# A macaron block (FFN, selective scan, FFN): softplus without VectorE, small norm factors on GpSimd, a third convolution buffer, the last half of y taken from the accumulator

## The diff under test

Softplus of chunks 1 to 7 has no VectorE instruction left: w - 1 becomes an Identity with bias -1 on ScalarE, the subtraction of e goes to GpSimd, max(x,0) becomes a Relu on ScalarE and the last addition goes to GpSimd. In chunk 0 the two VectorE instructions stay, and one subtraction goes from GpSimd to VectorE. The factors of the layernorms and of the RMS norms of the x-projection go from VectorE to GpSimd (the scaling of the rank part to ScalarE). The convolution takes turns over three buffers in place of two (the third is `th[0]`). In the last chunk the second half of y is read from `acc` and makes no round through DRAM.

```diff
         def normalise(free, ln_out, s, c, t_mv):
-            t = L.op("dve", lambda e: e.tensor_scalar(ve[:, :], mv[:, :, 1], EPS, None, ALU.add), t_mv, n=16)
-            t = L.op("pool", lambda e: e.tensor_tensor(rs[:, :], ve[:, :], mhalf[:, 0:4], ALU.pow), t, t_half, n=900)
-            t = L.op("dve", lambda e: e.scalar_tensor_tensor(
-                nb[:, :], mv[:, :, 0], -1.0, rs[:, :], ALU.mult, ALU.mult), t, n=4)
+            L.op("pool", lambda e: e.tensor_scalar(nb[:, :], mv[:, :, 0], -1.0, 0.0, ALU.mult, ALU.add), t_mv,
+                 *free.get("nb", ()), n=16)
+            t = L.op("pool", lambda e: e.tensor_scalar(ve[:, :], mv[:, :, 1], 1.0, EPS, ALU.mult, ALU.add), t_mv, n=16)
+            t = L.op("pool", lambda e: e.tensor_tensor(rs[:, :], ve[:, :], mhalf[:, 0:4], ALU.pow), t, t_half, n=400)
+            t = L.op("pool", lambda e: e.tensor_tensor(nb[:, :], nb[:, :], rs[:, :], ALU.mult), t, n=16)
...
+                a_buf = aa[:, 0, :], aa[:, 1, :], th[:, 0, :]
+                a_key = ("aa", 0), ("aa", 1), ("th", 0)
...
-                    r = i % 2
+                    r, a = i % 2, a_buf[i % 3]
...
             def x_proj(c, t_hi, t_lo, late):
-                t1 = L.op("dve", ... rr[:, :, 0:1] ...)
-                t2 = L.op("dve", ... rr[:, :, 1:3] ...)
+                t1 = L.op("pool", ... rr[:, :, 0:1] ...)
+                t2 = L.op("pool", ... rr[:, :, 1:3] ...)
...
                 for tt in range(4):
-                    L.op("dve", ... ssb[:, tt, 0:R] * rr ...)
-                    L.op("dve", ... bn[:, tt, 0:N] = ssb * rr * lnw ...)
-                    t_ct = L.op("dve", ... cT[:, c % 4, tt, :] = ssb * rr * lnw ...)
+                    t_ss = L.op("act", lambda e, tt=tt: e.activation(
+                        ssb[:, tt, 0:R], ssb[:, tt, 0:R], ACT.Copy, scale=rr[:, tt, 0:1]), t_rr, n=R)
+                # four L.op("pool", tensor_tensor mult) of 128x64 each: bn and cT times rr, then times lnw
...
             def softplus_steps(c, part):
-                t_q = D.op("dve", lambda e: e.scalar_tensor_tensor(
-                    w_, w_, 1.0, e_, ALU.subtract, ALU.subtract), t_w, n=n)
+                if c == 0:
+                    t_q = D.op("dve", lambda e: e.scalar_tensor_tensor(
+                        w_, w_, 1.0, e_, ALU.subtract, ALU.subtract), t_w, n=n)
+                else:
+                    t_w = D.op("act", lambda e: e.activation(w_, w_, ACT.Identity, bias=mone[:, :]), t_w, n=n)
+                    t_q = D.op("pool", lambda e: e.tensor_tensor(w_, w_, e_, ALU.subtract), t_w, n=n)
+                    t_m = D.op("act", lambda e: e.activation(x_, x_, ACT.Relu), t_e, n=n)
...
-                t_l = D.op("pool", lambda e: e.tensor_tensor(e_, e_, w_, ALU.subtract),
+                t_l = D.op("dve" if c == 0 else "pool", lambda e: e.tensor_tensor(e_, e_, w_, ALU.subtract),
                            t_l, n=n)
...
-                t_d = D.op("dve", lambda e: e.scalar_tensor_tensor(
-                    dl, x_, 0.0, e_, ALU.max, ALU.add), t_l, t_small[0] if stay else None, n=n)
+                if c == 0:
+                    t_d = D.op("dve", lambda e: e.scalar_tensor_tensor(
+                        dl, x_, 0.0, e_, ALU.max, ALU.add), t_l, t_small[0] if stay else None, n=n)
+                else:
+                    t_d = D.op("pool", lambda e: e.tensor_tensor(dl, x_, e_, ALU.add), t_l, t_m, n=n)
...
             def post(c):
-                    "(t p) n -> p t n", p=P), y_tok[g], *freed("xT")) for g in range(2)]
+                    "(t p) n -> p t n", p=P), y_tok[g], *freed("xT"))
+                       if (c, g) != (NCH - 1, 1) else y_tok[g] for g in range(2)]
+                y_src = [ysb[:, 0], acc if c == NCH - 1 else ysb[:, 1]]
```

More of the change, by code:

```diff
@@ L238, in macaron @@
         mhalf = sb("mhalf", [P, 12])
+        mone = sb("mone", [P, 1])
         hsave = sb("hsave", [P, NI, 4])
@@ L300, in macaron @@
             t_const = Z.dma(c0, dst, src)
+        Z.op("pool", lambda e: e.memset(mone[:, :], -1.0))
         t_half = Z.op("pool", lambda e: e.memset(mhalf[:, :], -0.5))
@@ L308, in macaron, with stats @@
         t_csh = Z.op("dve", lambda e: e.tensor_scalar(csh[:, 22:66], col(C_DS, 44), 0.5, None, ALU.mult))
-        def stats(tt, t_x):
+        def stats(tt, t_x, free):
             t = L.op("dve", lambda e: e.bn_stats(st[:, tt, :], tb[:, 4 + tt, :]), t_x)
-            return L.op("dve", lambda e: e.bn_aggr(mv[:, tt, :], st[:, tt, :]), t, n=16)
+            return L.op("dve", lambda e: e.bn_aggr(mv[:, tt, :], st[:, tt, :]), t, *free.get("mv", ()), n=16)
         def normalise(free, ln_out, s, c, t_mv):
-            t = L.op("dve", lambda e: e.tensor_scalar(ve[:, :], mv[:, :, 1], EPS, None, ALU.add), t_mv, n=16)
-            t = L.op("pool", lambda e: e.tensor_tensor(rs[:, :], ve[:, :], mhalf[:, 0:4], ALU.pow), t, t_half, n=900)
-            t = L.op("dve", lambda e: e.scalar_tensor_tensor(
-                nb[:, :], mv[:, :, 0], -1.0, rs[:, :], ALU.mult, ALU.mult), t, n=4)
+            L.op("pool", lambda e: e.tensor_scalar(nb[:, :], mv[:, :, 0], -1.0, 0.0, ALU.mult, ALU.add), t_mv,
[3 more added lines that the diff above has]
+            t = L.op("pool", lambda e: e.tensor_tensor(nb[:, :], nb[:, :], rs[:, :], ALU.mult), t, n=16)
             for tt in range(4):
@@ L328, in normalise @@
             free["tb4"] = free.get("tb4", ()) + (t_xn,)
+            free["nb"] = (t_xn,)
+            free["mv"] = (t,)
             return t_xn
@@ L334, in pre_norm @@
             for tt in range(4):
-                t_mv = stats(tt, t)
+                t_mv = stats(tt, t, free)
             free["tb4"] = ()
@@ L591, in tail @@
                     if not last_out:
-                        t_mv = stats(tt, t_r)
+                        t_mv = stats(tt, t_r, free)
                 if scale is None:
@@ L691, in prep_in @@
                 opened = []
+                a_buf = aa[:, 0, :], aa[:, 1, :], th[:, 0, :]
+                a_key = ("aa", 0), ("aa", 1), ("th", 0)
                 def finish():
                     i, r, b, t_c = opened.pop()
-                    t_th = C.op("act", lambda e: e.activation(pm[b][:, :], aa[:, r, :], ACT.Tanh), t_c, table="tanh")
+                    a = a_buf[i % 3]
+                    t_th = C.op("act", lambda e: e.activation(pm[b][:, :], a, ACT.Tanh), t_c, table="tanh")
                     t_u = C.op("dve", lambda e: e.scalar_tensor_tensor(
-                        hd[:, r, :], pm[b][:, :], 1.0, aa[:, r, :], ALU.add, ALU.mult), t_th, *freed(("hd", r)))
-                    free["aa", r] = (t_u,)
+                        hd[:, r, :], pm[b][:, :], 1.0, a, ALU.add, ALU.mult), t_th, *freed(("hd", r)))
+                    free[a_key[i % 3]] = (t_u,)
                     bank_free[b] = (t_u,)
@@ L715, in prep_in @@
                     cw = lambda k, i=i: hc(H_CW + 4 * i + k)
-                    t_c = C.op("act", lambda e, b=b, r=r, i=i, cw=cw: e.activation(
-                        aa[:, r, :], pm[b][:, :], ACT.Identity, bias=hc(H_CB + i), scale=cw(3)),
-                        t, *freed(("aa", r)), more=0.1)
+                    t_c = C.op("act", lambda e, b=b, a=a, i=i, cw=cw: e.activation(
+                        a, pm[b][:, :], ACT.Identity, bias=hc(H_CB + i), scale=cw(3)),
+                        t, *freed(a_key[i % 3]), more=0.1)
                     if even:
@@ L722, in prep_in @@
                     else:
-                        t_c = C.op("dve", lambda e, i=i, r=r: e.tensor_tensor(
-                            aa[:, r, 0:HALO], aa[:, r, 0:HALO], hfix[:, i, 0:HALO], ALU.add), t_c, t_fix, n=1)
+                        t_c = C.op("dve", lambda e, i=i, a=a: e.tensor_tensor(
+                            a[:, 0:HALO], a[:, 0:HALO], hfix[:, i, 0:HALO], ALU.add), t_c, t_fix, n=1)
                         free["hfix"] = (t_c,)
                     for k in range(1, 4):
-                        t_c = C.op("dve", lambda e, b=b, r=r, k=k, cw=cw: e.scalar_tensor_tensor(
-                            aa[:, r, k:TC], pm[b][:, 0:TC - k], cw(3 - k), aa[:, r, k:TC], ALU.mult, ALU.add),
+                        t_c = C.op("dve", lambda e, b=b, a=a, k=k, cw=cw: e.scalar_tensor_tensor(
+                            a[:, k:TC], pm[b][:, 0:TC - k], cw(3 - k), a[:, k:TC], ALU.mult, ALU.add),
                             t_c, more=0.06)
@@ L782, in x_proj @@
                     f()
[L783 to L786, removed]
+                t1 = L.op("pool", lambda e: e.tensor_scalar(rr[:, :, 0:1], ssq[:, :, 0:1], 1.0 / R, EPS,
+                                                            ALU.mult, ALU.add), t_q, *freed("rr"), n=16)
+                t2 = L.op("pool", lambda e: e.tensor_scalar(rr[:, :, 1:3], ssq[:, :, 1:3], 1.0 / N, EPS,
+                                                            ALU.mult, ALU.add), t_q, n=16)
                 free["ssq"] = (t2,)
@@ L791, in x_proj @@
                 for tt in range(4):
[L792 to L799, removed]
@@ L800, in x_proj @@
```

(32 more changed lines are left out.)

## What the kernel has to compute

```python
x = x + 0.5 * ffn(layernorm(x))            # gate/up 512->1408, silu(g)*u, down
x = x + attn(layernorm(x))
x = x + 0.5 * ffn(layernorm(x))
# attn:
h, gate = split(W_in @ x)                  # 1024 channels each
h = silu(causal_conv4(h) + conv_b)
ts, Bm, Cm = split(Wx @ h, [128, 16, 16])  # each RMS-normed, times its weight
delta = softplus(Wdt @ ts + dt_bias)
s_t = exp(delta_t * A) * s_{t-1} + delta_t * B_t * u_t   # for each channel and state n
y_t = sum_n C_t[n] * s_t[n] + D * u_t
return Wout @ (y * silu(gate))
```

## The kernel as it stood

| | before |
|---|---|
| median of 3 runs | 3165.14 us |
| profiled execution, its own time | 3156.53 us |
| its span | 3154.7 us |
| VectorE (DVE) busy | 2755.5 us, 87% |
| TensorE (PE) busy | 2470.9 us, 78% |
| GpSimd (POOL) busy | 1975.3 us, 63% |
| ScalarE (ACT) busy | 1615.8 us, 51% |
| granted TensorE clock, mean | 0.874 |

### Profiler output for the unedited kernel

How to read it: one execution, slowest core, us unless ns; L and a number is a source line. 1 busy time by engine, 2 the same in 40 slices (tenths; PEclk the granted TensorE clock), 3 DMA queues, 4 the chain that set the end, 5 groups by cost and what they waited for, 6 DMA issues and landing times. The chain is left out here.

```text
span 3154.7 us, 37032 instructions
## 1 busy us (share of the span) xinstructions
PE 2470.9 (78%) x12266; PEld 2005.8 (64%) x12266; DVE 2755.5 (87%) x3501; ACT 1615.8 (51%) x2701; POOL 1975.3 (63%) x1067
## 2 busy tenths in 40 slices
PE   6577676867877799768986789878987797787758
PEld 5466555756655677657765677657766575575546
DVE  5538999998998899999987899999998999999952
ACT  4445445554645555656545456555555555544412
POOL 2237656765864677666865567757785577776822
PEclk9768787987888899889988799899988997798879
DMA  7634551674476366864587356874677365665524
GB/s 271 226 111 137 195 176 57 207 241 133 138 280 239 111 200 205 288 217 159 172 277 250 106 191 202 285 250 137 201 238 275 107 227 193 201 234 184 191 99 132
DMA packets 296007, 610.78 MB, mean 194 GB/s; under 512 B 23040, under 2 KB 23808, under 8 KB 295808
## 3 DMA queue, kind: packets, MB, share of 16 engines
q1 hardware_dynamic: 295808, 608.32, 57.3%
HBM read 454.62 MB, written 153.62 MB: 193 GB/s over the span
## 5 line engine op out<-in xcount | busy, mean ns | idle before, releaser
L977 POOL TENSOR_TENSOR sbuf<-dus,bring 128x1024 f32<-128x1024 f32 x512 | 1228.5, 2417 | 496.5 <-PE pt L1017 364.0
L497 PE MATMUL pm<-xT,wring 128*128 128x512 f32 x4352 | 1142.8, 413 | 166.9 <-DVE hd L697 77.3
L497 PEld LDWEIGHTS pm<-xT,wring 128*128 128x128 f32 x4352 | 832.7, 197 | 346.3 <-issue 164.1
L991 ACT ACTIVATE pa<-dls,cst 128x512 f32<-128x512 f32 x1024 | 693.2, 687 | 616.8 <-DVE sbuf L1000 598.0
L1017 PE MATMUL pt<-ident,sbuf 128*128 128x128 f32 x4096 | 688.4, 310 | 304.7 <-DVE sbuf L1000 241.4
L1017 PEld LDWEIGHTS pt<-ident,sbuf 128*128 128x128 f32 x4096 | 537.9, 159 | 467.3 <-DVE sbuf L1000 303.9
L1028 DVE SCALAR_TENSOR_TENSOR acc<-pt,cT,acc 128x512 f32<-128x512 f32 x896 | 638.1, 738 | 92.5 <-PE pt L1017 86.4
L1000 DVE TENSOR_TENSOR_SCAN sbuf<-pa,sbuf 128x512 f32<-128x512 f32 x512 | 606.4, 1208 | 48.3 <-ACT pa L991 24.4
L1000 DVE TENSOR_TENSOR_SCAN sbuf<-pa,carry,sbuf 128x512 f32<-128x512 f32 x512 | 632.8, 1266 | 6.3 <-ACT pa L991 6.0
L569 PE MATMUL pm<-wring,act 128*128 128x512 f32 x2176 | 585.0, 413 | 36.7 <-DVE hd L914 23.8
L569 PEld LDWEIGHTS pm<-wring,act 128*128 128x128 f32 x2176 | 407.7, 195 | 128.0 <-DVE hd L914 25.8
(11 more groups left out here) (106 smaller groups left out, 1950.5 us busy)
## 6 DMA issues: line engine op xcount, KB each, us to landing
wring<-wsp SPq DMA_DIRECT2D x408, 512.0 KB, 4.2
bring<-b_d SPq DMA_DIRECT2D x256, 256.0 KB, 3.9
xn_d<-tb SPq DMA_DIRECT2D x24, 1024.0 KB, 9.2
xnb<-xn_d SPq DMA_DIRECT2D x21, 1024.0 KB, 7.2
x_d<-tb SPq DMA_DIRECT2D x16, 1024.0 KB, 6.0
u_d<-hd SPq DMA_DIRECT2D x64, 256.0 KB, 3.0
sg_d<-hd SPq DMA_DIRECT2D x64, 256.0 KB, 3.5
y_d<-acc SPq DMA_DIRECT2D x16, 1024.0 KB, 5.6
```

The lines of the kernel that those rows point to most:

```text
L497: f = lambda e, pw=pw, px=px, k=k, first=(i == 1), end=(i == total): e.matmul(pm[b][:, 0:n], lhs(pw, k), rhs(px, k), start=first, stop=end)
L977: t_p = S.op("pool", lambda e, s2=s2, s3=s3, h=h: e.tensor_tensor(sbuf[:, s3, h * m:(h + 1) * m, :], dus[:, h * m:(h + 1) * m, :], bring[: ...
L991: t_e = S.op("act", lambda e, k=k, i=i, pb=pb, n=n: e.activation(pa[pb][:, :], dls[:, k, :], ACT.Exp, scale=col(C_A + i * N + n)), dl_tok[ ...
```

## Expected

The prediction took VectorE to set the pace between about 400 and 2900 us. Gains of 103 us in that stretch, 9 at the end and 15 from opening and third buffer summed to 127 us, giving 3037 us, range 2980 to 3100.

## On the chip

Faster: a run takes 2.7% less time than it did.

| | before | after |
|---|---|---|
| median | 3162.41 us (4 runs, 3159.31 to 3170.47) | 3077.47 us (4 runs, 3075.5 to 3087.59) |
| profiled execution, its span | 3154.7 us | 3076.2 us |
| VectorE busy | 2755.5 us | 2604.1 us |
| VectorE idle (span less busy) | 399.2 us | 472.1 us |
| GpSimd busy | 1975.3 us | 2100.1 us |

The ratio is 0.9734, with a 95% interval of 0.9705 to 0.9763: 85 us less by the medians, 78.5 us by the spans of the two profiled executions.

What follows compares the result with a forecast made beforehand.

Steps and rivals of the forecast that it cites:

- VectorE bounds the kernel while the scan runs: Between about 400 and 2900 us VectorE sets the pace, busy for 372 to 377 of 400 us.
- 188 us come off VectorE in all: Whole kernel: softplus 104 us and small factors 89 us leave VectorE, chunk 0 adds 5; net about 188 us.
- 150 us of the 188 come off in the stretch: In the stretch that VectorE bounds, 150 us are counted; the rest lies in the opening, where VectorE has idle time.
- the 38 us that were set aside for the opening: Opening: the rest of the 188 us beyond the 150 counted in the stretch; VectorE has idle time there.
- VectorE's share of that stretch falls from 93% to 91%: In the 2500 us stretch, VectorE's 2331 us become 2181 / 0.91 = 2397 us: 103 us gained.
- GpSimd's stream is in order, its softplus work now stands between scan products: In the stretch, up to 7 us of softplus stands between GpSimd's scan products; three buffers cover that mostly.
- the 163 of the forecast: GpSimd's added work: 133 us from two softplus instructions in 28 parts and an estimated 30 us of small ones.
- Opening and third buffer, 15 us: The opening and the third convolution buffer together give 15 us, an estimate.
- The end, 9 us: At the end the store and the reload of y, 4.2 + 5.0 us, leave the chain: 9 us.
- The strongest way to the other side: VectorE waits for longer GpSimd and ScalarE softplus chains by more than its relief; 3195 us; chance of slower 0.04.

Runs made afterwards that it cites:

- small factors alone: The new normalise, stats, x_proj and dt0 put in the kernel before, nothing else: 3126.5 us against 3163.3, ratio 0.9875.

## Looking back

### Why the prediction was right in its direction and 40 us too low

Forecast were 3037 us in a range of 2980 to 3100; measured were 3077.5. The direction was right, the size was about two thirds of the forecast (85 of 127 us).

**What the change is worth and by what.** The kernel became faster because VectorE, which is busy for 93% of the time in which the scan runs, was relieved: with the softplus part alone the kernel took 3119.4 us and with the small factors alone 3126.5 us, against 3163.3 us before. That is 44 and 37 us, each with an interval of about 12 us to either side, and together 81 of the 85 us. The round trip of y at the end gives 10 us in the chain; the third convolution buffer gives nothing that could be told from zero (3082.5 us without it, 3077.5 with it, intervals overlapping).

**VectorE bounds the kernel while the scan runs: right in the main.** Taking 148.5 us off it shortened that stretch by 67 us, while a cut that took 153 us off TensorE there, in the kernel before, shortened it by 15. The forecast read VectorE as busy for 372 to 377 of every 400 us; that holds for four of the five such windows, and between 1400 and 1800 us it was 357.

**188 us come off VectorE in all: too much, it was 151.** The sum over the rows of the removed instructions is right, but two things weren't in it. First, an instruction that reads two SBUF tensors can stand until a running GpSimd instruction ends (an addition of three columns took 2.30 us beside one and 0.16 us without), and when its neighbours were removed, others took that wait over: the additions of three columns to the convolution took 43.0 us in the stretch after the change (30.9 + 12.1) and 28.1 us before. Second, VectorE's durations overlap (where two do, by a median of 0.08 us), and busy time counts an overlap once: the sum of all durations fell by 165 us and the busy time by 151, so 13 us of what left the engine had not been busy time. Some 9 us of the difference stay unexplained.

**150 us of the 188 come off in the stretch: right by luck.** It was 148.5 us. The reason given was that the rest lies in the opening, but the rows of the removed instructions sum to 182 us in the stretch, and VectorE's busy time in the opening fell by 2.6 us only. The number came out because the 38 us that were set aside for the opening happen to match the 37 us by which the whole was too high.

**VectorE's share of that stretch falls from 93% to 91%: this is the step that failed.** It fell to 90.1% (2311.5 of 2565 us; the forecast's stretch was 400 to 2900 us, the measured one runs from the first store of y to the last sum). One point sounds small, but this share decides what 150 us of freed work are worth: 103 us were forecast, 67 were measured. VectorE's idle time there rose from 172 to 254 us. Every other removal passed on the same kind of share: of 79 us of busy time that the softplus part alone took off, 32 were gained in the stretch; of 54 of the small factors alone, 26; of 55 when the softplus instructions were cut short without a replacement, 28; of 148.5 of the whole change, 67. The share is 0.40 to 0.51 each time, in one execution of each kernel. By the medians of the whole kernels and all of VectorE's busy time it is higher and less even: 44 of 82 us, 37 of 59, 37 of 51, and 85 of 151 with the 10 us of the end in it. So roughly half is what the runs support, and not one fixed share.

**"GpSimd's stream is in order, its softplus work now stands between scan products": a real cost, but a small one.** With GpSimd's two added instructions cut from 1024 to 8 columns the changed kernel took 3062.0 us, 16 us less by the medians and 20 by the ratios. VectorE's waits for scan products were 22 us after and 20 before. With 46 of ScalarE's added 59 us cut it took 3069.7 us, 8 us less. GpSimd's busy time grew by 125 us and not by the 163 of the forecast; about 20 us of the difference come from two groups of its instructions that were there before and got shorter (1228.5 to 1216.8 us and 316.3 to 308.6).

**Opening and third buffer, 15 us: mis-sized.** The first store of y came 4.5 us earlier, and no effect of the buffer is shown. **The end, 9 us: right**, 9.7 us in the chain, of which 2.2 were lost again behind it, mostly in the products of the last FFN (41.6 us against 40.2).

**Where the other half went.** It is in some 80 us of short waits of VectorE for exponentials, tanh, evictions and transposes. For the most part it isn't the work that the change added to GpSimd and ScalarE: with that cut, and TensorE's products shortened as well (46 us less on ScalarE, 128 on GpSimd, 185 on TensorE), 59 of the 82 us of new idle time stayed, and the stretch fell by 34 us only. With TensorE's products shortened before and after, and the added work cut, the change takes 156 us off VectorE and 86 off the stretch, so 70 us are still lost. TensorE's load as a whole isn't cleared by this, as the cut took only 7% of it. The waits for exponentials point at where the moved instructions stand rather than at how long they are: in the whole kernel they were 30 us before, 34 with the small factors alone, 34 with VectorE's softplus cut in its old order, but 61 with softplus moved, and 57 after the change with ScalarE's added work cut to 8 columns (65 uncut). What stays is an order of instructions fixed before the program runs and exchanges in pairs: the exponential of one scan is written to one of two PSUM buffers, and ScalarE waits for VectorE's scan to free it for 545 us in 439 waits after the change, while VectorE waits for the exponential for 65 us in 68. The removed instructions may have filled such gaps. No run changed only the order, or the number of those buffers, so this last step is an argument and not shown; the cause of the greater part of the loss stays open.

The strongest way to the other side, VectorE waiting for more than it was relieved of, stayed away.

### What to carry to other kernels

On an engine that is busy for 93% of a stretch, take a freed microsecond for about a half unless a run says more: here each removal, moved or cut, large or small, was worth 0.40 to 0.51 of the busy time that it took away in the stretch, and 0.5 to 0.7 by the medians of the whole kernel. To learn where the rest goes, keep the order of every engine and cut the columns of the instructions that are suspected: with ScalarE's added work cut the changed kernel gained only 8 us, although ScalarE was named by most of the new waits. Check what such a cut really removed, as VectorE's instructions of 8 columns kept 40 us and TensorE's remaining products got longer. And count what left the engine by its busy time after the change, not by the sum of the removed rows.

### What the runs showed of the hardware that was not expected

A VectorE instruction of three columns can take as long as the GpSimd instruction beside it. From the timeline of after (start, duration, what):

```profile
1005.86 2.40 POOL L1002 TENSOR_TENSOR sbuf<-dus,bring 128x1024 f32<-128x1024 f32 x1
1005.97 2.30 DVE L732 TENSOR_TENSOR th<-th,hfix 128x3 f32<-128x3 f32 x1
...
1015.47 2.38 POOL L1002 TENSOR_TENSOR sbuf<-dus,bring 128x1024 f32<-128x1024 f32 x1
1017.86 0.16 DVE L732 TENSOR_TENSOR aa<-aa,hfix 128x3 f32<-128x3 f32 x1 [0.31 <-ACT aa L725]
```

The first of the two begins 0.1 us after a GpSimd product and ends with it, at 1008.27 us against 1008.26. The second begins when the product has just ended and takes 0.16 us. Over the kernel these 32 additions have a median of 1.57 us (0.13 to 2.30). 28 of them begin during a GpSimd instruction and end within 0.03 us of its end; the other four take 0.16 us at most. Softplus instructions cut to 8 columns show the same, with medians of 0.17 and 0.76 us and up to 2.3 us. The sums and scans that read PSUM don't: they took 0.741, 1.210 and 1.270 us on average after the change and 0.738, 1.208 and 1.266 before, though GpSimd worked 125 us more. The Trainium skill, GPSIMD Engine Reference, section Key points, says that GpSimd shares its SBUF interfaces with VectorE, with contention for VectorE instructions that have two SBUF inputs or run in a two-port mode. This trace agrees: the additions and 8-column instructions shown here have two SBUF inputs, and those that kept their time have an input in PSUM.

It works the other way round too. From the timeline of before:

```profile
1195.16 2.30 DVE L874 SCALAR_TENSOR_TENSOR spx<-spx,spe 128x1024 f32<-128x1024 f32 x1 [0.17 <-POOL spe L868]
...
1196.33 3.40 POOL L977 TENSOR_TENSOR sbuf<-dus,bring 128x1024 f32<-128x1024 f32 x1
```

This GpSimd product begins while the softplus instruction runs (to 1197.46 us) and ends 2.27 us after it: 3.40 us in place of the usual 2.40.

Before the change 16 of the 512 products took over 2.5 us (up to 3.55), and 15 of these begin while a VectorE instruction with two SBUF inputs runs; after the change 4 took as long. The change removed most of the VectorE instructions that do this, which is why the product took 2.394 us on average after and 2.417 before. With VectorE's softplus cut to 8 columns and nothing added elsewhere, 4 such products were left and GpSimd's busy time fell by 21 us (1975.3 to 1954.4); with the small factors alone 18 were left.

The small factors were cheap to move. `nb` took 0.793 us for four columns on VectorE; on GpSimd it takes two instructions of 0.211 and 0.227 us.

The groups in question, of after:

```profile
L732 DVE TENSOR_TENSOR aa<-aa,hfix 128x3 f32<-128x3 f32 x24 | 32.7, 1364 | 12.4 <-ACT aa L725 12.4
...
L732 DVE TENSOR_TENSOR th<-th,hfix 128x3 f32<-128x3 f32 x8 | 12.1, 1513 | 2.7 <-ACT th L725 2.6
```

```profile
L323 POOL TENSOR_TENSOR nb<-nb,rs 128x4 f32<-128x4 f32 x24 | 5.5, 227 | 1.1
L319 POOL TENSOR_SCALAR nb<-mv 128x4 f32<-128x4 f32 x24 | 5.1, 211 | 62.4 <-DVE mv L315 61.8
```
